# The causal gate's shifted products: from 32-row tiles to 64-row tiles with zeroed queries

## The edit

The queries are kept twice: copy 0 has zeros in the rows of heads 1 and 3, copy 1 in those of heads 0 and 2 (columns 2 and 3 of `bo` hold the query scale times that pattern, columns 4 and 5 the pattern alone). The turned maxima are multiplied by the same pattern as they are added, so the shifted queries exist twice too. A shifted product then takes 64 rows, two heads, of the keys and of one copy, and the zeros remove the other head: the first half of a unit makes heads 0 and 2, the second heads 1 and 3. The number and width of the products stay. VectorE does two operations for one in `queries_out` and `shift_queries`, ScalarE two for one for the fourth group's queries. The scores read 32 rows as before.

```diff
         wffn = sb("wffn", [128, 2, FCOLS])
-        bo = sb("bo", [128, 2])
+        bo = sb("bo", [128, 6])
         ident = sb("ident", [128, 128])
...
         wlast = wattn[:, 1, :]
-        q1 = wlast[:, 0:4 * S].rearrange("p (j s) -> p j s", s=S)
+        q1 = [wlast[:, 0:4 * S].rearrange("p (j s) -> p j s", s=S),
+              qT[:, 2:4, :, :].rearrange("p t a c -> p (t a c)").rearrange("p (j s) -> p j s", s=S)]
         k1 = wlast[:, 4 * S:8 * S].rearrange("p (j s) -> p j s", s=S)
...
         pT1 = [vbuf[:, a, :].rearrange("p (g s) -> p g s", s=S) for a in (2, 3, 6, 7)]
-        q2 = pT[:, 0, 0:2, :, :].rearrange("p b c q -> p b (c q)")
-        most1 = pT[:, 0, 2:4, :, :].rearrange("p b c q -> p b (c q)")
+        q2 = pT[:, 0, :, :, :].rearrange("p b c q -> p b (c q)")
+        most1 = ffbuf[:, 0, 0:2, :]
         ot1 = pT[:, 1, :, :, :].rearrange("p b c q -> p (b c q)").rearrange("p (j s) -> p j s", s=128)
...
             act.wait_ge(f_projected, 8)
-            nc.scalar.mul(q1[:, 3, :], PROJ[3][1], float(CH) ** -0.5).then_inc(f_q3_ready, 1)
+            for a in range(2):
+                nc.scalar.activation(q1[a][:, 3, :], PROJ[3][1], ACT.Identity, scale=bo[:, 2 + a:3 + a]).then_inc(f_q3_ready, 1)
...
                     act.wait_ge(turned, 4 * n + i + 1)
+                    if n == 2 and i == 0:
+
+                        act.wait_ge(f_shifted, 32)
                     src = tq[:, 0, :].rearrange("p (i c) -> p i c", c=128)
...
                 dve.wait_ge(f_projected, 2 * j + 2)
-                nc.vector.tensor_scalar(q1[:, j, :], PROJ[j][1], float(CH) ** -0.5, None, ALU.mult).then_inc(f_q_ready, 1)
+                for a in range(2):
+                    nc.vector.tensor_scalar(q1[a][:, j, :], PROJ[j][1], bo[:, 2 + a:3 + a], None, ALU.mult).then_inc(f_q_ready, 1)
...
                 dve.wait_ge(f_shifted, past(2 * (u - 1)))
-                nc.vector.tensor_tensor(q2[:, u % 2, :], most_bank(u), q1[:, j, 128 * t:128 * t + 128],
-                                        ALU.add).then_inc(f_q2_ready, 1)
+                for a in range(2):
+                    nc.vector.scalar_tensor_tensor(out=q2[:, 2 * (u % 2) + a, :], in0=most_bank(u), scalar=bo[:, 4 + a:5 + a],
+                                                   in1=q1[a][:, j, 128 * t:128 * t + 128], op0=ALU.mult,
+                                                   op1=ALU.add).then_inc(f_q2_ready, 1)
...
+            dve.wait_ge(wk1_in_sem, 32)
             queries_out(0)
...
-                pe.wait_ge(f_q_ready, past(j - 1))
+                pe.wait_ge(f_q_ready, 2 * past(j - 1))
                 mm(PROJ[j][0], wk1[:, j, :], x1[:, :], start=True, stop=True).then_inc(f_projected, 1)
...
                 if j < 3:
-                    pe.wait_ge(f_q_ready, j + 1)
+                    pe.wait_ge(f_q_ready, 2 * (j + 1))
                 else:
-                    pe.wait_ge(f_q3_ready, 1)
+                    pe.wait_ge(f_q3_ready, 2)
                 pe.wait_ge(f_max_ready, u)
                 for g, rows in enumerate(GROUPS):
-                    mm(whole[g][:, 0:nk], q1[rows, j, 128 * t:128 * t + 128], k1[rows, j, 0:nk], start=True, stop=False)
+                    mm(whole[g][:, 0:nk], q1[g % 2][rows, j, 128 * t:128 * t + 128], k1[rows, j, 0:nk], start=True, stop=False)
                 for part in range(4):
...
                 for g in (first, first + 1):
-                    mm(paired[g][:, 0:nk], q1[GROUPS[g], j, 128 * t:128 * t + 128], k1[GROUPS[g], j, 0:nk],
+                    mm(paired[g][:, 0:nk], q1[g % 2][GROUPS[g], j, 128 * t:128 * t + 128], k1[GROUPS[g], j, 0:nk],
                        start=True, stop=False)
...
-                pe.wait_ge(f_q2_ready, count["most"])
+                pe.wait_ge(f_q2_ready, 2 * count["most"])
                 pe.wait_ge(f_o_copied, count["value"])
...
                 if u < ALONE:
-                    pe.wait_ge(f_q2_ready, u)
+                    pe.wait_ge(f_q2_ready, 2 * u)
                     pe.wait_ge(f_v_ready, 1)
...
                     pe.wait_ge(f_k_ready, 4)
-                    pe.wait_ge(f_q3_ready, 1)
-                pe.wait_ge(f_q2_ready, u + 1)
+                    pe.wait_ge(f_q3_ready, 2)
+                pe.wait_ge(f_q2_ready, 2 * u + a + 1)
                 pe.wait_ge(f_exp_ready, 2 * u + a)
                 for k in range(t + 1):
-                    for g in (2 * a, 2 * a + 1):
-                        done = mm(so[:, g % 2, 128 * k:128 * k + 128], k1[GROUPS[g], j, 128 * k:128 * k + 128],
-                                  q2[GROUPS[g], u % 2, :], start=True, stop=True)
+                    for r, rows in enumerate((slice(0, 64), slice(64, 128))):
+                        done = mm(so[:, r, 128 * k:128 * k + 128], k1[rows, j, 128 * k:128 * k + 128],
+                                  q2[rows, 2 * (u % 2) + a, :], start=True, stop=True)
                 done.then_inc(f_shifted, 1)
...
                         done = mm(tp[rows, 0, 128 * j:128 * j + 128], v1[:, k, 32 * h:32 * h + 32],
-                                  pT1[(2 * u + g // 2) % F_PAIRS][:, g % 2, 128 * k:128 * k + 128], start=(k == 0), stop=(k == t))
+                                  pT1[(2 * u + g % 2) % F_PAIRS][:, g // 2, 128 * k:128 * k + 128], start=(k == 0), stop=(k == t))
                 done.then_inc(f_values_ready, 1)
...
                 else:
-                    pe.wait_ge(f_q2_ready, 6)
+                    pe.wait_ge(f_q2_ready, 12)
                 tr(oc_bank(r), oc1, ident[:, :]).then_inc(f_oc_turned, 1)
...
-                        pe.wait_ge(f_q2_ready, ALONE)
+                        pe.wait_ge(f_q2_ready, 2 * ALONE)
                         pe.wait_ge(f_oF_ready, 1)
...
     one_row = (np.arange(128) % 32 == CH).astype(f32)[:, None]
+    heads = [((np.arange(128) // 32) % 2 == a).astype(f32)[:, None] for a in range(2)]
     qs, ks = a["ffn_q_scale"], a["ffn_k_scale"]
...
         "in_wo1": a["attn_Wo"],
-        "in_bo": np.concatenate([a["attn_bo"].reshape(D, 1), one_row], 1),
+        "in_bo": np.concatenate([a["attn_bo"].reshape(D, 1), one_row] + [h * f32(float(CH) ** -0.5) for h in heads] + heads, 1),
         "in_wattn": wattn.reshape(DEPTH * 128, WCOLS),
```

## What the kernel has to compute

```python
x = L0_attn_x                       # (8, 512, 128)
xn = layernorm(x)
s = attn(xn)                        # "the gate": causal attention, 16 heads of 8 channels, 512 tokens
g = silu(ffn(xn))                   # 6 layers: window attention (16 heads of 64) and a feed-forward part
out = x + s * g

# attn, for each head:
scores = where(causal, q @ k.T / sqrt(8), -inf)
ctx = softmax(scores) @ v           # then ctx @ Wo + bo
```

## The kernel as it stood

| | |
|---|---|
| median of 3 runs | 524.45 us |
| profiled execution: time of the slowest core | 523.75 us |
| span of that core in the profile (core 2) | 521.7 us |
| TensorE matmul busy | 493.2 us, 95% of the span |
| VectorE, ScalarE, GpSimd busy | 400.6, 348.8, 324.3 us |
| chain that ended last: TensorE's share | 85% |
| shifted products in that chain (line 877) | 5% |

### One profiled run, no edit

One profiled execution on the slowest core, in us unless ns is written; L12 is line 12 of the kernel. 1 busy time (PEld: TensorE's weight loads), 2 busy tenths in 40 slices (PEclk: granted clock), 3 DMA queues, 4 the chain that ended last, 5 costly groups with the idle time before them and its releaser, 6 DMA issues.

```text
span 521.7 us, 22631 instructions; the slowest of 8 cores (511.5 to 521.7 us)
## 1 busy us (share of the span) xinstructions
PE 493.2 (95%) x9374; PEld 359.4 (69%) x9374; DVE 400.6 (77%) x712; ACT 348.8 (67%) x668; POOL 324.3 (62%) x360
## 2 busy tenths in 40 slices
PE   4899899989999999999999999999999999999884
PEld 2477675457757777778767777677767777677773
DVE  2434443589988999989999899899998999888433
ACT  2325442456687787787878787787777877787633
POOL 3002322587976678866778768687686877767310
PEclk9969996799999999999999999999999999999976
DMA  7600000103311122112421034210342002210000
GB/s 206 213 3 3 4 1 1 32 21 118 121 43 48 50 73 83 43 29 100 125 84 43 18 108 126 85 43 18 110 125 84 26 20 74 85 45 23 24 3 20
DMA packets 14900, 32.31 MB, mean 62 GB/s; under 512 B 2256, under 2 KB 3664, under 8 KB 14544
## 3 DMA queue, kind: packets, MB, share of 16 engines
q1 hardware_dynamic: 14800, 30.87, 19.2%
HBM read 18.80 MB, written 0.26 MB: 37 GB/s over the span
## 4 chain that ended last, share of the span: by engine, by line
PE 85%; DVE 4%; issue 4%; POOL 3%; ACT 3%; DMA 1%; POOLq 0%; ACTq 0%; DVEq 0%
PE front L975 24%; PE tp L1052 8%; PE tq L987 8%; PE so L1043 8%; PE front L1075 6%; PE so L1011 5%; PE so L877 5%; PE tp L1025 4%; PE front L1083 4%; PE so L1004 2%; PE tp L893 2%; PE front L825 2%; DVE rots L685 1%; PE front L840 1%; POOL rots L403 1%
## 5 line engine op out<-in xcount | busy, mean ns | idle before, releaser
L975 PE MATMUL front<-wattn,x 128*128 128x512 f32 x288 | 150.4, 617 | 1.6 <-DVE rots L685 0.9
L411 POOL TENSOR_TENSOR rots<-rots,rn 128x512 f32<-128x512 f32 x96 | 99.2, 1044 | 54.0 <-DVE rn L709 50.5
L403 POOL TENSOR_TENSOR rots<-rots 128x512 f32<-128x512 f32 x96 | 120.9, 1277 | 6.2 <-DVE rots L685 6.2
L685 DVE TENSOR_TENSOR rots<-front,ltable 128x1024 f32<-128x1024 f32 x96 | 114.9, 1217 | 1.4 <-ACT sq L534 1.1
L423 POOL TENSOR_TENSOR p<-p,rinv 128x512 f32<-128x512 f32 x48 | 50.1, 1044 | 42.3 <-DVE rinv L741 42.3
L534 ACT ACTIVATE sq<-front 128x512 f32<-128x512 f32 x96 | 57.3, 597 | 23.7 <-PE front L975 23.6
L1043 PEld LDWEIGHTS so<-pT,vbuf 64*64 64x64 f32 x3072 | 50.3, 137 | 23.8 <-ACT pT L564 22.0
L433 ACT ACT_TABLE_LOAD x47 | 60.3, 1283 | 1.6 <-PEq L1165 0.8
L987 PE MATMUL tq<-ident,rots 128*128 128x128 f32 x384 | 59.6, 278 | 0.1
L693 DVE TENSOR_REDUCE n<-sq 128x16 f32<-128x1024 f32 x48 | 58.3, 1214 | 0.3
L975 PEld LDWEIGHTS front<-wattn,x 128*128 128x128 f32 x288 | 45.8, 195 | 17.4 <-issue 15.6
(11 more groups left out here) (126 smaller groups left out, 816.7 us busy)
## 6 DMA issues: line engine op xcount, KB each, us to landing
vbuf<-vbuf SPq DMA_DIRECT2D x48, 192.0 KB, 2.4
wattn<-in_wattn SPq DMA_DIRECT2D x20, 256.0 KB, 3.0
wattn<-in_wattn SPq DMA_DIRECT2D x2, 1664.0 KB, 10.6
wffn<-in_wffn SPq DMA_DIRECT2D x6, 537.5 KB, 5.6
wattn<-in_wattn SPq DMA_DIRECT2D x6, 512.0 KB, 4.9
vbuf<-vbuf SPq DMA_DIRECT2D x36, 64.0 KB, 2.2
wattn<-in_wattn SPq DMA_DIRECT2D x4, 384.0 KB, 3.9
vbuf<-in_mask SPq DMA_DIRECT2D x1, 608.0 KB, 6.7
```

The costliest lines, as they stand in the source:

```text
L403: nc.gpsimd.tensor_tensor(own, own, other, ALU.add).then_inc(added, 1)
L411: nc.gpsimd.tensor_tensor(r3, r3, rn[:, n % 2, at:at + H // 2].unsqueeze(2).broadcast_to([128, H // 2, DH]), ALU.mult).then_inc(normed, 1)
L685: nc.vector.tensor_tensor(rots[:, qk::2, part].rearrange("p k (h d) -> p k h d", d=DH), src.unsqueeze(1).broadcast_to([128, 2, H // 2, DH] ...
L975: mm(pj[:, i % 2, :], x[:, 128 * t:128 * t + 128], wattn[:, l % 2, 512 * i:512 * i + 512], start=True, stop=True).then_inc(proj_ready, 1)
```

## Timing with the edit

About level: a run takes 0.38% less time than it did.

The changed kernel takes 521.86 us (median of 20 runs, 520.83 us the lowest), beside 524.62 us for the kernel before in the same comparison. The ratio of the two is 0.9962, with a 95% interval of 0.9944 to 0.998: about 2 us, or 0.4%, faster, where 6 us were forecast.

The account below looks back on a forecast made before the run. The prediction took TensorE to bound the kernel, with its clock in the gate setting the slowest core. It summed 524.45 - 8 (clock regained) + 1.2 (copies) + 1 (lost overlap) to about 518.5 us, range 514 to 527.5.

Parts of the forecast that it names:

- The slowest cores lose time to a lower clock, not to work: In the gate, TensorE's falls to 1.2 GHz near 30 and 80 us cost some 10 us, 4 to 5 us each.
- More rows at work keep the clock: Shifted products in the gate occupy 128 array rows instead of 64, so the stretches ahead of both clock falls gain.
- zeros would not count as work: Strongest counter-case for the shifted products: nothing comes back, the costs stand, about 527 us; no separate chance given.
- Some 8 us come back: The slowest core moves toward core 0 as its clock falls go, regaining some 8 of 10.2 us.
- Lost overlap of 1 us, 1.5 at the most: Shifted products no longer run beside score products: 0.1 us per later half unit, 16 of them; 1 us in the sum.
- The copies cost 1.2 us: At the gate's start, the second query copy delays first scores and first shifted product, about 1.2 us together.
- a delay of the first scores: At the gate's start, the second query copy holds up the first score products by up to 0.68 us.
- one of the first shifted product: At the gate's start, the second query copy delays the first shifted product by 0.60 us.
- VectorE's second operation in each unit: The second shifted query adds some 0.28 us on VectorE per gate unit, mostly hidden behind the first half.
- The chance of 0.57 on a gain of over 0.5%: For the whole kernel: faster by over 0.5% 0.57, within 0.5% 0.23, slower by over 0.5% 0.20.

## Looking back

### Why the prediction was right in its mechanism and wrong in its size

**The main cause.** Without its copies, the tile of 64 rows alone takes the kernel from 524.19 to 519.37 us (ratio 0.9905, 0.987 to 0.994), as TensorE then keeps 2.4 GHz through the causal attention on all 8 cores. (That kernel leaves out the separation of the heads, so only its time is meant.) The copies that the change needs give back about half: with them the kernel is 0.4% faster (0.9962, 0.9944 to 0.998) and takes 521.86 us. With the copies and tiles of 32 rows it takes 528.64 us (ratio 1.0086 to the 524.19 us).

**The slowest cores lose time to a lower clock, not to work: right.** The forecast read 10.2 us between two cores of one execution as TensorE's clock falling to 1.2 GHz near 30 and 80 us. In the kernel before, 52 of 144 core spans of 18 executions had a mean clock under 0.975; with 64 rows alone none of 40, in the changed kernel 3 of 144. In the profiled execution the four cores of the kernel before with both long falls took 8.3 to 10.95 us more in the gate than the one with none, so 4 to 5 us for each fall was right too.

**More rows at work keep the clock: right, and shown for the early fall.** With 64 rows alone the same instructions run at the same times up to the place near 27 us where the kernel before falls, and only the rows of two half units of shifted products differ; 7 of 8 cores fell there before, none with 64 rows. For the late fall the taller tiles are shown to be what keeps the clock, as it fell again on 4 of 8 cores when only the last eight units went back to 32 rows. There the sequence of products changes as well, and which of the two does it is open. It was held possible that zeros would not count as work. The changed kernel has zeros in half of the head rows of its shifted queries, so a product still holds 9 rows of them that are not zero (8 channels and the maximum), as before the change; and in its profiled execution no core fell late. Putting the tiles back to 32 rows, with the copies kept and a longer wait for them, brought both falls back. The Trainium skill, in "TensorE: Matmul & The Clock Gate", section "What's actually happening", says that a monitor sets the array's clock by how busy the array has lately been; the runs here agree that the clock follows the array's recent work, and near 27 us the difference was in the rows of the tiles, with TensorE's instructions at the same times.

**Some 8 us come back: about right, in part by luck.** The median over executions of the slowest core's span goes from 522.1 to 517.3 us with 64 rows alone, and that after they have paid 2.7 us of lost overlap: 4.8 + 2.7 = 7.5 us came back. In the gate it was more: the slowest core of the kernel before had lost 10.95 us there to its falls, and with 64 rows no core lost any. But the slowest core is then another one, held up by a fall near the end of the program (the last section), which the forecast did not have.

**Lost overlap of 1 us, 1.5 at the most: this term was mis-sized.** It measured 2.72 us at equal clock (113.35 against 110.63 us from the first score product to the first normalised input of a feed-forward part). The forecast took 0.1 us for each of 16 late half units, a figure with no row behind it, of which the product is 1.6 us, and put 1 us into the sum. In truth the chain of waits had shifted and score products alternating within 1.41 us, and they take 1.94 us one after the other in tiles of 64 rows: some 0.5 us where two met. The early units, which the forecast left out, added 0.64 us, as their shifted products had run beside the mask products of the next scores. The alternation stood in the chain of waits of the kernel before, in pieces of 0.05 to 0.27 us, and was not added up. The Trainium skill, in the same page, section "The mechanism", says that a weight load overlaps running matmuls only where the row groups differ. By that, tiles of 64 rows leave the scores no free quarter; the trace agrees, with 0.65 us of unbroken shifted products ahead of 0.42 us of scores. Tiles of two sizes also follow each other now; whether that costs something of its own the runs do not separate.

**The copies cost 1.2 us: right up to the gate's end, and mis-sized for the kernel.** The forecast added a delay of the first scores and one of the first shifted product, and took VectorE's second operation in each unit as mostly hidden. From the first score product to the first normalised input of a feed-forward part the copies measured 1.28 us; the wait ahead of the first scores, which lies outside that, was 0 to 0.89 us by core. But the slowest core's median span is 519.95 us with them and 517.3 us without, 2.65 us apart. (The two figures are from two comparisons, in which the kernel before took 524.62 and 524.19 us.) Of the rest, 0.72 us stands in two steps of the layers, as told below. The 0.65 us that are left are not assigned. The short early falls that the changed kernel still has, on 3 of 8 cores in the profile where 64 rows alone had none, cost these cores 1.4 to 2.8 us against the others. The copies bring two waits of TensorE just ahead of that place, the one before the first scores and 1.40 instead of 0.73 us before the first shifted product, and on 16 of 16 cores with copies and early tiles of 64 rows the fall came where the first of them was 0.39 us or more and nowhere else. That the waits, and not the zeros, make those falls was not tried.

**The sum.** Forecast: 8 us back, 2.2 us paid, 518.5 us. By the spans of the slowest cores: 7.5 us back, 2.7 us for the rows and 2.65 us for the copies paid, 2.15 us left (522.1 to 519.95 us). The sign and the gain were right; the costs, 5.35 us, were more than twice the 2.2 us allowed for, and the measured 2.8 us between the medians (524.62 to 521.86 us) is less than half of the forecast 6. The chance of 0.57 on a gain of over 0.5% went to a step that the copies took away: with one copy of the queries the gain was 0.95%.

### What to carry to other kernels

Where several cores run one program and their spans differ by 2%, look at the granted clock of each in windows before anything else: a change that costs every core 4 us at equal clock can still win, as the metric is the slowest core. Taller tiles for the same products can hold the clock, but they take away the row groups in which a neighbouring product ran; add up the pieces of the chain in which two lines alternate before giving a price for that. And a needed preparation (here a second copy) can cost more than what it adds on the path where it stands: the copies took 1.28 us in the gate and 2.65 us of the slowest core. Last, when one kind of fall is gone, the slowest core is set by the next, so the metric gets back less than the falls had cost.

### What the runs showed that was not expected

**The spread between the cores.** The quickest core of an execution has a median span of 510.85 us before, 512.9 with 64 rows alone, 515.9 after the change; the slowest has 522.1, 517.3 and 519.95 us. The change narrowed the spread from 11 to 4 us and moved the quick end by 5 us.

**Two steps of the layers grew by 0.72 us together in every kernel with copies.** The times between normalised inputs of the feed-forward part mostly repeat to a few hundredths of a microsecond. From the 19th to the 20th and from there to the 21st they are 16.88 and 16.52 us on core 4 of the kernel before and on core 4 with 64 rows alone, and 17.24 and 16.88 us on core 4 of the changed kernel. All 24 cores of the three kernels with copies show it, none of the 16 without. None of the lines that were changed runs there. Both places are on VectorE. First 64 rows alone, then the changed kernel, core 4 of each:

```profile
442.08 2.36 DVE L685 TENSOR_TENSOR rots<-front,ltable 128x1024 f32<-128x1024 f32 x2
...
448.21 0.29 DVE L699 TENSOR_SCALAR n<-n 128x32 f32<-128x32 f32 x1
```

```profile
445.17 2.36 DVE L694 TENSOR_TENSOR rots<-front,ltable 128x1024 f32<-128x1024 f32 x2 [0.33 <-PE tq L996]
...
451.29 1.18 DVE L708 TENSOR_SCALAR n<-n 128x32 f32<-128x32 f32 x1
```

In the first step an operation starts 0.33 us after the one before it, though the product that is named as its releaser had ended at 444.79 us; in the second a small operation takes 1.18 us where it takes 0.29. Such a long case of it stands in every kernel about once in four steps (1.18 us at 431.33 us in the first of these two, at 434.06 us in the second); with the copies, which give VectorE 19 operations more, there is one more of them. The cause is open.

**Without its falls, TensorE's clock still isn't 1.00.** With 64 rows alone, the mean clock of the cores is 0.979 to 0.989, as the last stretch is partly at the lower level in every kernel: 0.75 to 0.89 from 480 to 510 us. A fall that begins between 470 and 480 us is the next to set the slowest core. With 64 rows alone, ten microseconds of core 0, the slowest (core 4, the quickest, has 0.99 there):

```profile
480.00:490.00 10.00, 10.00 (x245) 0.70 0.01 2
```

Cores 0, 2, 6 and 7 of that kernel read 0.70 to 0.78 there, their time from the 22nd to the 23rd normalised input is 16.85 to 17.03 us, and their spans are 516.1 to 517.3 us; the other four read 0.99 or 1.00, take 14.08 to 14.31 us for it and have spans of 512.5 to 515.5 us. So it costs some 2.7 us. In the changed kernel no core had it, in the kernel before one. What brings it on was not tried.
